# Adaptive-norm transformer block: softmax reciprocals taken in pairs, products three steps behind the scores, column sums and weight transposes one step on

**Profiler page.** One profiled execution on the slowest core, in us unless ns is written; L12 is line 12 of the kernel. 1 busy time (PEld: TensorE's weight loads), 2 busy tenths in 40 slices (PEclk: granted clock), 3 DMA queues, 4 the chain that ended last, 5 costly groups with the idle time before them and its releaser, 6 DMA issues. The chain is left out here.

```text
span 907.6 us, 13997 instructions
## 1 busy us (share of the span) xinstructions
PE 876.4 (97%) x4138; PEld 722.0 (80%) x4138; DVE 766.7 (84%) x1013; ACT 694.3 (76%) x1678; POOL 546.2 (60%) x468
## 2 busy tenths in 40 slices
PE   5989999999999999999999999999999998899998
PEld 4768888888888888788888888878888776678887
DVE  4899898989888988988898889888988997978555
ACT  3788888888888888888888888878788787563342
POOL 2557665766585757566757565756676587752222
PEclk9999999999999999999999999999999999999999
DMA  9010001000100001000100010001000000000001
GB/s 276 21 47 12 1 1 36 13 1 1 35 12 0 0 9 38 0 0 1 46 0 0 2 46 0 0 1 46 0 0 0 1 1 0 1 1 7 19 23 47
DMA packets 18568, 16.99 MB, mean 19 GB/s; under 512 B 3536, under 2 KB 17744, under 8 KB 18512
## 3 DMA queue, kind: packets, MB, share of 16 engines
q1 hardware_dynamic: 18512, 16.40, 5.8%
HBM read 14.30 MB, written 2.10 MB: 18 GB/s over the span
## 5 line engine op out<-in xcount | busy, mean ns | idle before, releaser
L766 PE MATMUL score<-qk 128*128 128x512 f32 x1536 | 404.6, 399 | 9.9 <-POOL qk L398 5.9
L1082 DVE TENSOR_REDUCE nmax<-score 128x1 f32<-128x1024 f32 x256 | 311.7, 1218 | 84.7 <-PE score L766 81.9
L766 PEld LDWEIGHTS score<-qk 128*128 128x128 f32 x1536 | 281.3, 189 | 74.0 <-ACT prob L632 9.4
L632 ACT ACTIVATE prob<-score,nmax 128x1024 f32<-128x1024 f32 x256 | 283.7, 1108 | 55.5 <-DVE nmax L1082 54.8
L1093 DVE SCALAR_TENSOR_TENSOR psumw<-prob,rz,psumw 128x1024 f32<-128x1024 f32 x224 | 315.3, 1408 | 0.2
L398 POOL TENSOR_TENSOR qk<-praw,qk 128x512 fp32r<-128x512 f32 x124 | 196.4, 1584 | 190.6 <-ACT qk L533 190.6
L410 POOL TENSOR_TENSOR attn<-attn,ysc 128x256 f32<-128x256 f32 x248 | 239.7, 969 | 69.0 <-ACT ysc L560 59.2
L530 ACT ACTIVATE praw<-proj 128x512 f32<-128x512 f32 x126 | 75.6, 600 | 63.9 <-PE proj L735 62.1
L560 ACT ACTIVATE ysc<-ybank,colsum 128x256 f32<-128x256 f32 x242 | 100.5, 469 | 10.2 <-POOL attn L410 7.7
L735 PE MATMUL proj<-hTh,wqkh 128*128 128x512 f32 x252 | 99.7, 395 | 0.2 <-ACT praw L530 0.2
L735 PE MATMUL proj<-hTh,wqkl 128*128 128x512 f32 x252 | 98.8, 392 | 0.0
(11 more groups left out here) (160 smaller groups left out, 1052.2 us busy)
## 6 DMA issues: line engine op xcount, KB each, us to landing
wraw<-in_L_attn_w_qkv SPq DMA_DIRECT2D x24, 256.0 KB, 2.9
x<-in_L_attn_x SPq DMA_DIRECT2D x4, 512.0 KB, 7.8
woraw<-in_L_attn_w_o SPq DMA_DIRECT2D x8, 256.0 KB, 2.6
out<-attn SPq DMA_DIRECT2D x16, 128.0 KB, 1.7
prob<-in_L_wmod SPq DMA_DIRECT2D x2, 512.0 KB, 6.7
wdraw<-in_L_ffn_wq_down SPq DMA_DIRECT2D x1, 704.0 KB, 4.5
attn<-in_L_ffn_wq_gate SPq DMA_DIRECT2D x1, 640.0 KB, 8.2
attn<-in_L_ffn_wq_up SPq DMA_DIRECT2D x1, 640.0 KB, 5.5
```

The lines of the kernel that those rows point to most:

```text
L632: nc.scalar.activation(prob[:, t % 4, :], score[t % 2][:, :, :], ACT.Exp, bias=nmax[:, t % 4:t % 4 + 1], scale=1.0, accum_out=zsum[:, t % ...
L766: last = nc.tensor.matmul(score[buf][:, h, :], st[:, tile], mov[:, h * BANK:(h + 1) * BANK], start=n == 0, stop=n == 2)
L1082: nc.vector.tensor_reduce(nmax[:, t % 4:t % 4 + 1], score[t % 2][:, :, :], AX.XY, ALU.max, negate=True).then_inc(max_done, 1)
```

**Old kernel.**

| what | value |
|---|---|
| time, median of 3 runs | 906.69 us (906.56 to 906.77) |
| the profiled execution: its own time, its span | 909.46 us, 907.6 us |
| busy over the span: PE, PEld, DVE, ACT, POOL | 876.4, 722.0, 766.7, 694.3, 546.2 us |
| busy in 388 to 482 us (about one pair): PE, DVE, ACT, POOL | 93.78, 82.33, 79.31, 60.40 us of 94.00 |
| DVE idle before the row maximum for the scores, same stretch | 12.2 us in 19 waits |
| PE's weight loads idle for the exponential, same stretch | 0.7 us in 2 waits |
| reciprocal (DVE) | 256 of 0.153 us |
| product into the running sum (DVE) | 224 of 1.408 us |
| granted TensorE clock over the span | 0.996 |

**Task.**

```
mod = (silu(c) @ wmod).reshape(2, 6, 1, -1)        # sa, ca, ga, sb, cb, gb
h = layernorm(x) * (1 + ca) + sa                   # x is [2, 1024, 256]
qkv = h @ w_qkv                                    # 16 heads of 128
probs = softmax(q @ k^T / sqrt(128))               # [2, 16, 1024, 1024]
values = einsum('bhqk,bhkd->bhkd', probs, v)       # v times the COLUMN SUMS of probs
x = x + ga * (values @ w_o)
h = layernorm(x) * (1 + cb) + sb
x = x + gb * ffn(h)                                # int weights, scales, silu(gate) * up, down
```

**Change tried.** One reciprocal of two columns is taken in every even step, for the tiles of the two steps before. The product of a tile joins the running sum three steps behind its scores instead of two. The transposes and reads of the running sum, and the transposes of the value weights with their evictions, come one step later. The y schedule is computed from these constants and shifts with them.

```diff
--- before.py
+++ after.py
@@ -63,11 +63,11 @@
     UNIT = [(0, 0), (1, 0), (0, 1), (1, 1)]
 
 
-    CSTEP, CEV = 3, (3, 5)
-
-
-    T_AT, M0_AT, M1_AT = 6, 13, 14
-    T_EV, M0_EV, M1_EV = 7, 14, 15
+    CSTEP, CEV = 4, (4, 6)
+
+
+    T_AT, M0_AT, M1_AT = 7, 13, 14
+    T_EV, M0_EV, M1_EV = 8, 14, 15
     WO_AT, WQK_AT = 9, (2 * QT + 1, 3 * QT + 1)
 
 
@@ -1085,7 +1085,7 @@
             def run_acc(p, t):
 
                 s, par, buf = t % STEPS, (t % STEPS) // QT % 2, t % 4
-                dve.wait_ge(rz_done, p * STEPS + t + 1)
+                dve.wait_ge(rz_done, p * (STEPS // 2) + t // 2 + 1)
                 if s % QT == 0:
                     last = nc.vector.tensor_scalar_mul(psumw[:, par, :], prob[:, buf, :], rz[:, buf:buf + 1])
                 else:
@@ -1097,7 +1097,8 @@
 
             def run_rz(p, t):
                 dve.wait_ge(exp_done, p * STEPS + t + 1)
-                nc.vector.reciprocal(rz[:, t % 4:t % 4 + 1], zsum[:, t % 4:t % 4 + 1]).then_inc(rz_done, 1)
+                at = slice((t - 1) % 4, (t - 1) % 4 + 2)
+                nc.vector.reciprocal(rz[:, at], zsum[:, at]).then_inc(rz_done, 1)
 
             def statistics2(n):
 
@@ -1132,9 +1133,9 @@
                         split_hT(0, NB - 1, HT_AT[t])
                     if last and t in GUARD_AT:
                         next(guard)
-                    if not (first and t < 2):
-                        run_acc(p, t - 2)
-                    if not (first and t < 1):
+                    if not (first and t < 3):
+                        run_acc(p, t - 3)
+                    if t % 2 == 0 and not (first and t < 2):
                         run_rz(p, t - 1)
                     if last and t == STAT_AT:
                         statistics2(0)
@@ -1148,8 +1149,9 @@
             with dve.Fori(1, PAIRS - 1) as p:
                 pair(p, False, False)
             pair(PAIRS - 1, False, True)
+            run_acc(PAIRS, -3)
+            run_rz(PAIRS, -1)
             run_acc(PAIRS, -2)
-            run_rz(PAIRS, -1)
             run_acc(PAIRS, -1)
 
             def residual(t):
```

**Outcome.** Slower: a run takes 2.9% more time than it did.

The changed kernel takes 932.62 us (932.36 to 932.99, four runs) where the kernel before took 906.62 us beside it (906.0 to 906.77): a ratio of 1.0288, 95% interval 1.0275 to 1.0301, so 26.0 us slower. The profiled spans differ by 23.0 us (930.6 against 907.6), because the profiled execution of before happened to be 2.8 us longer than its median. The granted clock is 0.994 and 0.996, so it plays no part.

What follows compares the result with a forecast made beforehand. The prediction took TensorE to set the pace: 15 stops of 0.7 us behind ScalarE's pile (+10.5 us), less about 1.5 us from VectorE, gave +9 and 915.5 us. Range 907.5 to 922 us, eight times in ten; slower 0.80.

Steps and rivals of the forecast that it cites:

- TensorE sets the pace in the middle pairs: In the stretch of one head pair, TensorE was claimed to bound the kernel, 93.78 us busy of 94.00.
- the saved reciprocals come out of idle time: On VectorE, the 128 reciprocals saved (20 us in all) were claimed to come mostly out of time waiting for scores.
- The pile in step 4: ScalarE's sums, scaling, projection and exponential end at about 5.7 us against TensorE's 5.0, stopping it for about 0.7 us.
- The pile in step 20: Same ScalarE queue as in step 4, with the first y tile scaled there too; claimed stop of TensorE about 0.7 us.
- Later products hold up nothing.: VectorE's later products were claimed to cost nothing: the exponential's buffer is still free before its maximum is.
- In steps 12, 14, 28 and 30 the pile just fits: In these longer steps of a pair, ScalarE's queued work was claimed to just fit, with no stop counted.
- VectorE gives 1.5 us back in the last pair: At the last pair's end, where projections are gone and VectorE paces the steps, perhaps 1.5 us was to be gained.
- fifteen stops of 0.7 us and 1.5 back: Two places per pair, one in the first, at 0.7 us make +10.5 us; less VectorE's 1.5, the sum is +9.

**Why the prediction had the right cause and too small a size.**

Steps are counted within a pair of heads, 0 to 31, four units of eight; in each TensorE computes one score tile, VectorE its row maximum and ScalarE its exponential. The main cause of the 26 us is that ScalarE's reads of the column sums were moved by one step, from odd steps into the even ones in which ScalarE also evicts a projection (copies it out of its bank), and that TensorE's two thinnest steps moved with them. Four reads (1.1 us), in steps 4 and 20 a scaling (0.8) and the two projection copies (1.2) then stand in ScalarE's queue before one exponential, whose score bank TensorE wants two steps later. Before, the reads and the scaling stood in steps 3 and 19 without the copies, and the exponential behind them ended 4.67 us behind its scores; in the changed kernel it ends after 5.23 us in step 4 and 6.06 in step 20, with 4.56 us of TensorE's work to cover it. Shown by: the kernel before with only the shifted constants took 926.25 us (2.17% of the 2.88%). Moving the projections into odd steps took the changed kernel from 932.62 to 917.71 us and a middle pair from 96.70 to 95.16 us; in the kernel before, where it brings about the same meeting, it took the time from 907.86 to 924.07 us and a middle pair from 94.08 to 95.47 (over 5 of those 16 us are in the first pair, 3 of them in steps where no sums are read). And making the reads nearly free in the changed kernel gave 914.53 us, though the same edit on the kernel before was not run.

The y schedule, which spreads TensorE's y products over the steps and follows the same constants, has a part in this that no run isolates. Steps 4 and 5 held 6.15 us of TensorE's work before and hold 4.56 now; by this sum the exponential of 5.23 us would not have stopped TensorE in the old steps 4 and 5. Set against the place that it had before (steps 3 and 4 with 5.01 us, exponential 4.67), the stop at step 5 comes from an exponential that ends 0.56 us later and from 0.45 us less of TensorE's work. At step 21 TensorE's work is the same 4.56 us as at its old place (steps 19 and 20); of the 1.39 us by which the exponential ends later, 1.16 are the copies, and the rest goes with the step in front, which has one matmul less than it had (2.85 against 3.08 us). With the projections moved, or the reads made nearly free, 0.3 us stayed at step 5, as the exponential still ended at 4.74 and 4.71 us there.

Point by point, what the prediction said:

- TensorE sets the pace in the middle pairs, and the saved reciprocals come out of idle time. Right in the main: with products halved on the kernel before a middle pair only fell from 94.08 to 93.62 us.
- The pile in step 4 stops TensorE for 0.7 us. Right in kind and nearly in size: 0.81 us. Two errors cancelled in part: the two steps hold 4.56 us (2.16 and 2.40), not 5.0, because the first four transposes stand ahead of the scores and so in the step before; and as they made that step 3.08 us long instead of 2.5, ScalarE was free earlier in step 4 and the exponential ended at 5.2, not 5.7.
- The pile in step 20 costs the same 0.7 us. This is the step that failed most: it cost 1.65 us, where before 0.24 stood. The exponential in front of it started 3.42 us behind its scores instead of 2.81 as in step 3, because VectorE arrived late at step 19, and step 19 is shorter than step 3 (2.85 against 3.08 us); together these make the 0.83 us between the two places.
- "Later products hold up nothing." Wrong. VectorE loses 0.86 us in step 17 to a product stretched to 2.14 us beside GpSimd's weight split. Before, the cheap first product of the unit (0.74 us) came in the next step and caught up; with products three steps behind it comes one step too late, and the row maximum of step 19 starts 2.19 us behind its scores, where it is 1.67 in the kernel before and 1.71 with the constants alone. With the constants alone, products still two steps behind, step 21 is 0.48 us shorter and the kernel 6 us faster than the changed one (2.8 us of it in pairs 1 to 6, 2.9 in pair 7 and behind). Halving the products to 512 columns agrees with the size: it takes 2.20% of the time before off the changed kernel and 1.66% off the kernel before, a difference of some 5 us.
- In steps 12, 14, 28 and 30 the pile just fits. Wrong for step 30: step 31 is 0.35 us longer than its matmuls, since the projection copied behind the pile reaches GpSimd late and the next scores wait for its split. The read of the transposed weights, also moved from an odd to an even step (7 to 8), was not in the sum at all: 0.19 us in step 9.
- VectorE gives 1.5 us back in the last pair. Wrong in sign: pair 7 and what follows took 5.5 us more of span. With the constants alone that stretch took 215.4 us, 2.5 over before, so some 2.9 us of it go with the later products and paired reciprocals. One wait holds 1.7 us: ahead of the scores of step 24 of the last pair TensorE waits 5.00 us for GpSimd's split of a projection instead of 3.27, with the constants alone as well as in the changed kernel, and 5.16 with the reads made nearly free, so it is not ScalarE's pile. Which instructions hold the rest was not isolated; the last product ends 11.6 us behind the last scores instead of 10.7.
- The sum: fifteen stops of 0.7 us and 1.5 back, +9 us. The loop pairs alone lost 2.66 us each, 16.0 of the 23.0 us of span, where the prediction had 1.4. The forecast of slower held; the range, 907.5 to 922 us, did not.

Left open: the paired reciprocal was never run without the later product, nor the y schedule without the sums' move, and the last pair's 5.5 us are measured but only in part assigned.

**What to carry to other kernels.**

In a software pipeline whose engines alternate duties by step parity, moving one duty by one step need not be neutral, even if no engine's work changes: list, engine by engine, what else stands in the new step ahead of the instruction that frees the scarce buffer, sum it there, and set against it what the waiting engine has to do in just those steps after the change (here 4.56 us, not 6.15). A lag that one engine brings into that step adds to the pile in full, so look two or three steps back for the longest and the cheapest piece and see whether the change separates them. An edit that helps the changed kernel must be run on the kernel before as well: halving the products looked like nearly a full cure (19 us) and was one for 5. Such a control is read by stretches and not by its total, since a third of the loss that moved projections brought the kernel before lay in its first pair.

**What the runs showed of the hardware.**

A product on VectorE with two operands in SBUF, 1.28 us by itself, took 2.14 us where it started inside GpSimd's 1.29 us weight split: 475.85 beside 475.62 in the changed kernel, 472.99 beside 472.76 with the constants alone. The product ended 1.08 us after the split did, close to its whole length. This is what the Trainium skill states in "SBUF — State Buffer", section "SBUF: two separate sides": the port pair that VectorE and GpSimd share is an "exclusive lock", taken also by a VectorE operation with two SBUF inputs against a GpSimd operation that reads SBUF; it is held for the whole instruction, and the later of the two waits. By that rule the product would end about 1.28 us behind the split, and the trace has 1.08, so it agrees to within 0.2 us. With products halved to 512 columns, the one that started inside the split (468.79 beside 468.56, in the changed kernel) took 1.61 us where its fellows took 0.74, a delay of 0.87 us and so the same as for the full one (0.86): the delay goes with the split, not with the length of the product.
